# Shorter eigenvalue sweeps laid evenly over four LSTM layers, and the input gate products moved from VectorE to GpSimd

**Trace summary.** One profiled execution on the slowest core, in us unless ns is written; L12 is line 12 of the kernel. 1 busy time (PEld: TensorE's weight loads), 2 busy tenths in 40 slices (PEclk: granted clock), 3 DMA queues, 4 the chain that ended last, 5 costly groups with the idle time before them and its releaser, 6 DMA issues.

```text
span 1607.0 us, 20795 instructions
## 1 busy us (share of the span) xinstructions
PE 1297.6 (81%) x4822; PEld 809.3 (50%) x4822; DVE 1210.9 (75%) x6178; ACT 680.3 (42%) x1364; POOL 378.0 (24%) x401
## 2 busy tenths in 40 slices
PE   4767666797787779898899999998888169999970
PEld 3656553333344434477333333337777148888860
DVE  7888887989899985444998887874666338888864
ACT  2333324643344434411333333323344158888860
POOL 1000000000000003122700000010777626666660
PEclk8555557999888889988899999998889579999995
DMA  9339920000000000000500000000111247778749
GB/s 346 97 134 336 334 74 0 0 0 0 1 0 0 0 1 0 0 1 0 210 1 0 1 0 0 1 2 1 50 53 54 86 132 246 246 245 246 248 155 318
DMA packets 82507, 145.55 MB, mean 91 GB/s; under 512 B 17408, under 2 KB 57504, under 8 KB 81376
## 3 DMA queue, kind: packets, MB, share of 16 engines
q1 hardware_dynamic: 73312, 125.53, 24.1%
q0 software_dynamic: 9088, 18.89, 3.3%
HBM read 76.34 MB, written 67.99 MB: 90 GB/s over the span
## 4 chain that ended last, share of the span: by engine, by line
PE 60%; DVE 26%; POOL 5%; issue 4%; ACT 4%; DMA 1%; SPq 1%; POOLq 0%; ACTq 0%; DVEq 0%
PE PS L1721 8%; PE PS L1711 7%; PE PS L1651 6%; PE PS L1658 5%; PE PS L1814 4%; PE PS L1816 4%; PE PS L1815 4%; POOL slots L534 4%; PE PS L1713 3%; PE PS L1749 2%; PE PS L1594 2%; PE PS L1759 2%; PE PS L1690 1%; DVE REC L873 1%; PE PS L1535 1%
## 5 line engine op out<-in xcount | busy, mean ns | idle before, releaser
L1651 PE MATMUL PS<-Hh,WL 128*128 x504 | 226.0, 601 | 60.7 <-ACT CX L1418 41.9
L1651 PEld LDWEIGHTS PS<-Hh,WL 128*128 128x128 f32 x504 | 105.5, 213 | 174.6 <-issue 162.3
L541 POOL DMA_INDIRECT shares_out<-NXT,SEND x156 | 159.9, 1025 | 114.8 <-DVE NXT L1324 75.5
L496 POOL TENSOR_TENSOR X<-X,Hh 128x512 f32<-128x512 f32 x16 | 26.5, 1690 | 653.0 <-DVE Hh L992 653.0
L1455 ACT ACTIVATE CX<-PS,B 128x512 f32<-128x512 f32 x128 | 87.3, 685 | 189.0 <-PE PS L1713 188.9
L534 POOL DMA_INDIRECT slots<-XROW,SLOT x128 | 123.1, 961 | 89.4 <-DVE SLOT L1241 47.0
L1721 PE MATMUL PS<-CX,W 128*128 128x512 f32 x256 | 141.9, 641 | 0.0
L1658 PE MATMUL PS<-NX,WL 128*128 128x512 f32 (+1 forms) x288 | 122.1, 571 | 22.6 <-DVE NX L992 22.5
L1341 DVE TENSOR_TENSOR HIDL<-NX,HIDH 128x512 fp32r<-128x512 f32 x156 | 109.1, 700 | 41.2 <-ACT NX L1513 37.1
L1711 PE MATMUL PS<-Hh,W 128*128 (+1 forms) x256 | 133.2, 602 | 1.2 <-ACT WL L1436 0.9
L1418 ACT ACTIVATE CX<-PS,BLS 128x512 f32<-128x512 f32 (+1 forms) x126 | 76.5, 635 | 108.2 <-PE PS L1658 56.6
(11 more groups left out here) (464 smaller groups left out, 3010.7 us busy)
## 6 DMA issues: line engine op xcount, KB each, us to landing
slots<-LG SPq DMA_DIRECT2D x30, 1188.0 KB, 15.0
W1T<-wsplit SPq DMA_DIRECT2D x39, 512.0 KB
W2T<-wsplit SPq DMA_DIRECT2D x39, 512.0 KB, 3.9
XR<-slots SPq DMA_DIRECT2D x39, 264.0 KB, 2.7
XROW<-shares_out SPq DMA_DIRECT2D x16, 512.0 KB, 7.9
X<-xT SPq DMA_DIRECT2D x4, 1024.0 KB, 10.3
W<-f1w SPq DMA_DIRECT2D x2, 2048.0 KB, 12.2
wsplit<-W1T SPq DMA_DIRECT2D x8, 512.0 KB, 2.7
```

Of the source, the lines that this page charges most:

```text
L541: g.indirect_dma_start(shares_out, bass.IndirectOffsetOnAxis(ap=SEND[:, k % SENDS, q:q + 1], axis=0), BACK[:, k % 2, q * P:(q + 1) * P], N ...
L1651: ins = mm(wide(PS[:, 4 * u + k, :], p), WIH[:, p - 1, k, :], window(p, i, u, t), start=True, stop=(t == 0))
```

**Starting point.**

| what | us |
|---|---|
| median of three runs | 1608.86 |
| lowest and highest run | 1607.86, 1610.26 |
| the profiled execution's own time | 1608.8 |
| its span in the trace | 1607.0 |
| TensorE (PE) busy | 1297.6 |
| VectorE (DVE) busy | 1210.9 |
| ScalarE (ACT) busy | 680.3 |
| GpSimd (POOL) busy | 378.0 |

**Task.**

```python
x = x + gnn0(layernorm(x))   # two graph convolutions, then LSTMs over windows of 1, 2, 3 and 4 nodes
x = x + ffn0(layernorm(x))   # 32 small experts, one per token
x = x + gnn1(layernorm(x))   # mixing by the eigenvectors U of the normalised Laplacian of adj
x = x + ffn1(layernorm(x))   # 8 experts, two per token

# one LSTM step, in a window of p nodes
g = x_t @ Wih.T + h @ Whh.T + bias
i, f, gg, o = jnp.split(g, 4, axis=-1)
c = sigmoid(f) * c + sigmoid(i) * tanh(gg)
h = sigmoid(o) * tanh(c)

# gnn1
L_norm = d_inv_sqrt[:, None] * L * d_inv_sqrt[None, :]
_, U = jnp.linalg.eigh(L_norm)
```

**Patch.** The sweeps beside the LSTM layers become 5, 4, 4 and 4, and the two passes beside the expert layer have 9 and 8 (before 8 and 8). A sweep is rewritten from 35 pieces to 31 by folding some operations together. The pieces are laid in proportion over all places beside the LSTM layers. For every step but the first of a window, the product of input gate and candidate is computed by GpSimd, and some of its residual additions are put between these products.

```diff
-BESIDE_LSTM = (5, 5, 4, 4)
-BESIDE_FFN = ((2, 8),)
+BESIDE_LSTM = (5, 4, 4, 4)
+SWEEP_PIECES = 31
+BESIDE_FFN = ((1, 9), (1, 8))
...
+            halves_of = NT // plan(SKIPS)[2]
+
+            def residual(t):
+                pool.wait_ge(L[SKIPS, "h"], 2 + 2 * SKIPS * (t // halves_of + 1))
+                x = batches_of(X[:, tok(t)])
+                g.tensor_tensor(x, x, by_batch(t // GROUP, t % GROUP), ALU.add).then_inc(S["f0", "res"], 1)
+
+            tiles_added = 0
+            for p in range(2, SKIPS + 1):
+                windows, batches, pairs = plan(p)
+                cols = windows * batches
+                for i in range(pairs):
+                    for t in range(1, p):
+                        for u in range(2):
+                            n = i * (2 * p) + (2 * t + u)
+                            pool.wait_ge(L[p, "act"], n + 3)
+                            g.tensor_tensor(GT[u][:, 0, 0:cols], GT[u][:, 0, 0:cols], GT[u][:, 2, 0:cols], ALU.mult)\
+                             .then_inc(input_product, 1)
+                            if p == SKIPS and i > 0:
+                                residual(tiles_added)
+                                tiles_added += 1
+            for t in range(tiles_added, NT):
+                residual(t)
...
-                    yield from after(lc.made(v.tensor_scalar(lrow(W3), lrow(DD), one(KAP), None, ALU.add)))
-                    yield from after(lc.made(v.tensor_tensor(lrow(W1, 1), lrow(W3, 1), lrow(W3, 0, m1), ALU.mult)))
+                    yield from after(lc.made(v.tensor_tensor(lrow(W1, 1), lrow(WK, 1), lrow(WK, 0, m1), ALU.mult)))
...
-                    yield from after(lc.made(v.tensor_scalar(lf[:, MM, :], lf[:, MM, :], 1e-37, None, ALU.max)))
...
-            def beside_lstm(pieces):
-                for _ in range(pieces):
+            def room(p, t):
+                return 3 if t == 0 else 7 if p == 3 else 10
+
+            all_room = sum(4 * plan(p)[2] * room(p, t) for p in range(1, SKIPS + 1) for t in range(p))
+            rooms, laid = [0], [0]
+
+            def beside_lstm(p, t):
+                rooms[0] += room(p, t)
+                due = SWEEP_PIECES * sum(BESIDE_LSTM) * rooms[0] // all_room
+                while laid[0] < due:
+                    laid[0] += 1
                     next(eigenvalues, None)
...
                                 v.tensor_tensor(c, c, gate(1), ALU.mult).then_inc(L[p, "fc"], 1)
-                                v.tensor_tensor(gate(0), gate(0), gate(2), ALU.mult).then_inc(L[p, "fc"], 1)
-                                dve.wait_ge(L[p, "fc"], i * (4 * (p - 1)) + 4 * (t - 1) + 2 * u + 2)
+                                dve.wait_ge(L[p, "fc"], i * (2 * (p - 1)) + 2 * (t - 1) + u + 1)
+                                products[0] += 1
+                                dve.wait_ge(input_product, products[0])
                                 v.tensor_tensor(c, c, gate(0), ALU.add).then_inc(L[p, "c"], 1)
```

More of the change, by code:

```diff
@@ L245, in build @@
         SC3 = sb("SC3", [NODES, 3, 3])
-        lf = sb("lf", [NODES, 42, LEAF + 1])
+        lf = sb("lf", [NODES, 43, LEAF + 1])
         UU = sb("UU", [NODES, 2, NODES])
@@ L277, in build @@
         stored = sem("stored")
+        input_product = sem("input_product")
         block = ctx.enter_context(nc.Block())
@@ L657, in _ @@
                 range(24)
-            (L0, L1, L2, L3, L4, L5, L6, L7, L8, L9, L10, L11, L12, L13, L14, L15, KAP, PAR) = range(24, 42)
+            (L0, L1, L2, L3, L4, L5, L6, L7, L8, L9, L10, L11, L12, L13, L14, L15, KAP, PAR, WK) = range(24, 43)
             m1 = LEAF - 1
@@ L663, in leaf_rows @@
                 v.memset(lf[:, 0:IX, :], 0.0)
-                ch(v.memset(lf[:, IX + 1:42, :], 0.0))
+                ch(v.memset(lf[:, IX + 1:43, :], 0.0))
                 v.memset(one(PAR), 1.0)
@@ L684, in leaf_rows @@
                 ch(v.tensor_tensor(lrow(B, 1), lrow(W2, 1), lrow(W2, 1), ALU.mult))
+                ch(v.tensor_scalar(lrow(WK), lrow(DD), one(KAP), None, ALU.add))
             def leaf_sweeps(lc, count):
@@ L715, in leaf_sweeps @@
                     yield from after(lc.made(v.scalar_tensor_tensor(one(L6), one(L5), one(L5), one(L4), ALU.mult, ALU.add)))
-                    v.tensor_scalar(one(L7), one(L5), 0.0, 0.5, ALU.is_ge, ALU.subtract)
-                    v.tensor_scalar(one(L8), one(L6), 2.0, None, ALU.mult)
+                    sign = lc.made(v.tensor_scalar(one(L7), one(L5), 0.0, 0.5, ALU.is_ge, ALU.subtract))
                     v.tensor_scalar(lrow(T2), lrow(ST), one(L1), one(L12), ALU.is_equal, ALU.mult)
                     yield from after(lc.made(v.tensor_scalar(one(L9).bitcast(I32), one(L6).bitcast(I32), 0.5, HALF_EXPONENT, ALU.mult, ALU.add)))
+                    lc.wait(sign)
+                    v.tensor_scalar(one(L8), one(L6), one(L7), 2.0, ALU.mult, ALU.mult)
+                    v.tensor_scalar(one(L7), one(L7), 0.5, None, ALU.mult)
                     v.tensor_scalar(lrow(T3), lrow(OHL), one(L11), None, ALU.mult)
                     v.tensor_scalar(lrow(NW), lrow(T2), -1.0, 1.0, ALU.mult, ALU.add)
+                    v.tensor_tensor(lrow(V), lrow(DD), lrow(T2), ALU.mult)
                     v.tensor_tensor(lrow(BW), lrow(B), lrow(T2), ALU.mult)
@@ L727, in leaf_sweeps @@
                     yield from after(lc.made(v.scalar_tensor_tensor(one(L14), one(L13), one(L6), one(L9), ALU.mult, ALU.add)))
-                    v.tensor_scalar(one(L9), one(L14), 0.5, None, ALU.mult)
+                    v.scalar_tensor_tensor(one(L9), one(L14), one(L7), one(L5), ALU.mult, ALU.add)
+                    v.tensor_tensor(lrow(V), lrow(V), lrow(NW), ALU.add)
                     yield from after(lc.made(v.reciprocal(one(L13), one(L14))))
                     root = lc.made(v.scalar_tensor_tensor(one(L13), one(L13), one(L8), one(L9), ALU.mult, ALU.add))
-                    yield from after(root)
-                    root = lc.made(v.scalar_tensor_tensor(one(L13), one(L13), one(L7), one(L5), ALU.mult, ALU.add))
                     yield from after(root)
@@ L738, in leaf_sweeps @@
                     v.tensor_tensor(one(L15), lrow(DD, 0, 1), lrow(DD, 1, 2), ALU.is_lt)
-                    done = lc.made(v.scalar_tensor_tensor(lrow(QW), lrow(DD), one(L13), lrow(T2), ALU.add, ALU.mult))
+                    v.scalar_tensor_tensor(lrow(QW), lrow(DD), one(L13), lrow(T2), ALU.add, ALU.mult)
+                    done = lc.made(v.scalar_tensor_tensor(STEPS0[:, :, 0, 0], lrow(T2), one(L13), lrow(V), ALU.mult, ALU.add))
                     yield from after(done)
-                    v.tensor_tensor(one(L14), one(L14), one(L12), ALU.mult)
-                    yield from after(lc.made(v.tensor_tensor(STEPS0[:, :, 0, 0], lrow(QW), lrow(NW), ALU.add)))
-                    v.scalar_tensor_tensor(one(L14), one(L15), one(L11), one(L14), ALU.mult, ALU.add)
+                    flag = lc.made(v.tensor_tensor(one(L14), one(L14), one(L12), ALU.mult))
                     v.tensor_copy(STEPS1[:, 0:1, :, :], STEPS0[:, 0:1, :, :])
@@ L753, in leaf_sweeps @@
                         if far == 1:
+                            lc.wait(flag)
+                            v.scalar_tensor_tensor(one(L14), one(L15), one(L11), one(L14), ALU.mult, ALU.add)
+                        if far == 2:
                             v.scalar_tensor_tensor(one(L14), one(L1), 0.0, one(L14), ALU.is_equal, ALU.mult)
+                        if far == 4:
+                            v.tensor_scalar(one(L14), one(L14), -2.0, 1.0, ALU.mult, ALU.add)
                         yield from after(lc.made(v.tensor_tensor(STEPS1[:, far:, :, :], TERMS[:, 0, 0:n], TERMS[:, 1, 0:n], ALU.add)))
[L756 to L759, removed]
                     n = LEAF // 2
@@ L762, in leaf_sweeps @@
                     v.tensor_copy(lf[:, PP, 1:n + 1], STEPS1[:, 0:n, 0, 0])
+                    v.tensor_tensor(one(PAR), one(PAR), one(L14), ALU.mult)
                     yield from after(lc.made(v.tensor_tensor(lf[:, PP, n + 1:], TERMS[:, 0, 0:n, 0, 0], TERMS[:, 0, 0:n, 0, 1], ALU.add)))
@@ L769, in leaf_sweeps @@
                     yield from after(done)
-                    yield from after(lc.made(v.tensor_scalar(lf[:, MM, :], lf[:, MM, :], 1e-37, None, ALU.max)))
                     v.tensor_tensor(lrow(A1, 1), lrow(BW, 1), lrow(MM, 0, m1), ALU.mult)
                     yield from after(lc.made(v.reciprocal(lf[:, RM, :], lf[:, MM, :])))
-                    v.tensor_tensor(lrow(A1, 1), lrow(A1, 1), lrow(RM, 1), ALU.mult)
-                    v.tensor_tensor(lrow(A2, 1), lf[:, MM, 2:LEAF + 1], lrow(RM, 1), ALU.mult)
-                    yield from after(lc.made(v.tensor_tensor(lrow(GA), lrow(GA), lrow(RM), ALU.mult)))
+                    v.scalar_tensor_tensor(lrow(A1, 1), lrow(RM, 1), 1e37, lrow(A1, 1), ALU.min, ALU.mult)
+                    v.scalar_tensor_tensor(lrow(A2, 1), lrow(RM, 1), 1e37, lf[:, MM, 2:LEAF + 1], ALU.min, ALU.mult)
```

(10 more changed lines are left out.)

**Effect.** The kernel now needs 0.65% less time.

The changed kernel takes 1598.11 us, the median of four runs (1597.69 to 1599.71), beside 1608.56 us for the kernel before (1607.86 to 1610.26). The ratio is 0.9935, with a 95% interval of 0.9918 to 0.9953: 10.4 us faster, where 35 us were forecast. The span of the profiled execution is 1596.0 us.

The account below looks back on a forecast made before the run. VectorE was taken to bound the LSTM layers until its pieces run out near 605 us, then TensorE. 68 us won, less 9 (last half layer), 16 (contention) and 8 (waits), gave 35 us: 1574 us, 8 times in 10 1553 to 1598.

Parts of the forecast that it names:

- 68 us from the first three LSTM layers: Layers with windows 1, 2, 3: shorter, thinner laying saves 8, 25 and 35 us, each place keeping 0.63 of its pieces.
- 8 for waits that show there: Between steps: waits that now show take back about 8 us of the gain.
- 9 in the last layer: Last LSTM layer: first half slightly shorter; second half, which had no pieces, about 9 us longer.
- 16 for the products on GpSimd: 36 input gate products on GpSimd: contention costs 0.4 to 0.6 us each, 15 to 20 us; 16 in the sum.
- That VectorE sets the pace in the first three LSTM layers: LSTM layers until pieces run out near 605 us: VectorE busy 37.56 and 36.98 of 40 us, TensorE some 30.
- That the product's move to GpSimd wins nothing, and that the two engines hold each other up: LSTM products: 23 us of VectorE not counted as won; beside GpSimd's additions a product takes 2.01 us, not 0.6 to 0.7.
- That shorter sweeps bring nothing in the expert layer, and that one more costs nothing: Expert layer: eigenvector chain ends with 4.09 us waiting for TensorE, so shorter sweeps bring nothing, one more costs nothing.
- That all of the LSTM gain reaches the end: Behind the LSTM layers: what they gain reaches the kernel's end, as the eigenvector chain already waits for TensorE.
- The way to a slower kernel, about 1620 us: LSTM layers: GpSimd products late, 1.5 us each of 36; second half 9 us more; 0.06 chance of slower by over 0.2%.

**Why the prediction was too high in its gain.**

The forecast was 1574 us, 35 us faster, with 8 chances in 10 for 1553 to 1598 us; the kernel became 10.4 us faster, 1598.1 us.

The main cause of the measured outcome is the even laying of the eigenvalue pieces. With the other parts of the change in place, it is worth 33.8 us (1631.9 us with the old laying, 1598.1 with the new). The other two parts take back most of it: the shorter sweeps alone made the kernel 3.2 us slower (1611.9 beside 1608.7 us), and the products on GpSimd cost 8.4 us (1598.1 against 1589.7 us with them on VectorE). By steps from kernel to kernel: 3.2 slower for the sweeps, 22.2 faster for the laying with the products on VectorE, 8.4 slower for the products, in all 10.6 us faster.

The forecast was a sum: 68 us from the first three LSTM layers (those with windows of 1 to 3 nodes), less 8 for waits that show there, less 9 in the last layer, less 16 for the products on GpSimd. By the traces the 60 us became 46.5 (310.2 to 263.7 us, with the products on VectorE), the 9 us became 23.2, and the 16 us became 9.7. That makes 13.6 us in place of 35, and the expert layer behind does start 13.8 us earlier. So two terms failed, by 13.5 and by 14.2 us, and the third, set too high, hid 6.3 us of that.

- **That VectorE sets the pace in the first three LSTM layers, and that the gain there comes from fewer pieces per place: right.** They took 268.7 us instead of 310.2. Of the 41.5 us, 14.6 are TensorE's own busy time (239.8 to 225.2 us), with the granted clock at 0.93 instead of 0.89, and 26.8 are less idle time.
- **The size of that gain, 68 us before deductions: mis-sized.** It took VectorE's eigenvalue work per place to fall with the count of pieces, to 0.63. A piece grew from 2.7 to 3.2 instructions, so VectorE's eigenvalue instructions in the first three layers fell from 1582 to 1153 (1289 in all, less 136 of the cell updates and output products), to 0.73. The forecast's 68 us, scaled from 0.37 to 0.27, would be about 50 us (an estimate). With the products on VectorE those layers won 46.5 us; with GpSimd's, 41.5.
- **The last layer, "second half about 9 us longer, first half slightly shorter": the step that failed in its mechanism.** The second half grew by 26.3 us (53.2 to 79.5) and the first by 1.1. Of the 26.3 us, 7.6 are matmuls at the lower clock (TensorE busy 55.1 us instead of 47.6 for the same matmuls), and 18.8 are idle, 8.4 of them in the wait behind the last LSTM matmul. The forecast had taken the half as TensorE's with room beside it. It had 25 us in which VectorE was idle, and the change put 37 us more on VectorE there (27.7 to 64.8 us busy): 83 pieces, at a third of a microsecond about 28 us, and the pieces of the first half that run late on top. With the 83 pieces laid elsewhere the half fell to 64.4 us, and with the products on VectorE and the pieces left there it stayed at 76.5, so the pieces and not the products are the larger part of the growth. How much of it is their amount and how much their place ahead of the output products is not shown: with all of them ahead of the cell updates the half took 77.6 us, but TensorE still waited up to 7.77 us for an output product.
- **That the laying there was a mistake would be the wrong lesson.** With nothing beside the second half, the other stages grew by 25.9 us for the 15.1 that it gave back, and the kernel took 1605.8 us, no faster than before the change (ratio 0.9995).
- **That the product's move to GpSimd wins nothing, and that the two engines hold each other up: right; the 16 us of loss were set too high.** Measured against the products on VectorE, the loss is 8.4 us under the even laying (and 20.0 under the old one). Under the old laying, in the second half, a cell update takes 3.85 us instead of 2.02: VectorE waits 1.23 us for GpSimd's product, and its addition takes 1.93 instead of 0.69 us beside GpSimd's residual addition. In the changed kernel VectorE idled 29.9 us for 36 products.
- **That shorter sweeps bring nothing in the expert layer, and that one more costs nothing: right.** It took 407.19 us before and 407.12 after, and the chain of eigenvectors again waited about 4.1 us for TensorE at its end.
- **That all of the LSTM gain reaches the end: nearly.** The expert layer starts 13.8 us earlier and the span ends 11.0 us earlier. The difference is lost in the two layers behind it, whose code is the same; the cause stays open.
- **The way to a slower kernel, about 1620 us** (late GpSimd products and the second half, while the even laying wins little), did not come about: the even laying won much. With the old laying and GpSimd's products the kernel did get slower, 1631.9 us, but with no pieces in the second half.

The clock: after gaps of 4.55 and 3.78 us in the second half, four matmuls (eight records) took 6.77 and 6.59 us instead of 3.60. The Trainium skill ("TensorE: Matmul & The Clock Gate", section "HAM oscillation — how this bites in real kernels") describes the same swing, there with a wait for a transfer, behind which the next matmuls start at the lower clock; the trace agrees. So the price of these two gaps was 1.7 and 1.8 times their length, as with 4.55 us of waiting and 3.2 us of slow matmuls. Shorter gaps had no fixed price: with the products on VectorE, one of 2.40 us was followed by eight records in 3.69 us and one of 1.96 us by eight in 5.40.

**What to carry to other kernels.**

Filler work that is dealt out by count must be sized by its instructions: when the pieces are rewritten, their weight changes, and a shorter chain of heavier pieces can cost more in every place. Spread it over the whole stretch, but reckon each stage as no shorter than the larger of both engines' sums, late work from the stage ahead included, with the waits between the engines on top: the half that took 79.5 us had VectorE busy for 64.8 and TensorE for 55.1. Before an elementwise product moves from VectorE to GpSimd, look in the trace for a VectorE instruction with two inputs that ran beside a GpSimd one.

**What the runs showed of the hardware.**

- Two products on both engines that start together, 128x512 in f32, don't overlap: 0.69 us on VectorE, then 1.77 us on GpSimd counted from its start, of which the last 1.23 us are idle time of VectorE (GpSimd's product took 1.26 us at a place where none of VectorE's began with it); the same two in a row on VectorE are done in 1.3 us.
- The granted clock moved TensorE's busy time for the same matmuls by amounts that the forecast had no term for: thinner filler in the first three layers gave back 14.6 us, and filler in the last layer's second half took 7.6 us.
- The same 36 products on GpSimd cost 20.0 us under the old laying (whose four runs spread over 14 us) and 8.4 us under the even one. Why the one costs more than twice the other was not taken apart.
